# Dummy products on TensorE in the places where it would wait, in a two-layer decoder on one core

**Profiler page.** One profiled execution on the slowest core, in us unless ns is written; L12 is line 12 of the kernel. 1 busy time (PEld: TensorE's weight loads), 2 busy tenths in 40 slices (PEclk: granted clock), 3 DMA queues, 4 the chain that ended last, 5 costly groups with the idle time before them and its releaser, 6 DMA issues. The chain is left out here.

```text
span 2047.4 us, 38731 instructions
## 1 busy us (share of the span) xinstructions
PE 1831.2 (89%) x15222; PEld 986.6 (48%) x15222; DVE 1349.0 (66%) x2353; ACT 1131.6 (55%) x1657; POOL 968.3 (47%) x1021
## 2 busy tenths in 40 slices
PE   7987999889999999999999999999994695888688
PEld 3476888756663333333333333333332593666444
DVE  1445777775668999999999999997102444565522
ACT  2261566555425777677777767777771453555311
POOL 1011455469505878787787878788780100000000
PEclk9998999989999999999999999999996757899789
DMA  6002544557662111110111101100101005533000
GB/s 213 0 1 53 128 121 117 129 146 174 194 188 68 21 23 24 24 24 13 24 24 23 24 13 23 24 1 6 47 27 58 3 1 144 202 132 132 1 1 9
DMA packets 103179, 132.20 MB, mean 65 GB/s; under 512 B 8879, under 2 KB 94707, under 8 KB 102644
## 3 DMA queue, kind: packets, MB, share of 16 engines
q1 hardware_dynamic: 102148, 128.39, 22.9%
q10 hardware_dynamic: 864, 1.51, 0.3%
HBM read 89.78 MB, written 38.55 MB: 63 GB/s over the span
## 5 line engine op out<-in xcount | busy, mean ns | idle before, releaser
L1124 DVE TENSOR_REDUCE c_top<-c_ps 128x1 f32<-128x500 f32 x1344 | 827.9, 671 | 85.1 <-PE c_ps L872 38.0
L792 POOL TENSOR_SCALAR c_values<-c_values 125x896 f16<-125x896 f32 x768 | 719.8, 937 | 268.6 <-ACT c_values L1340 235.2
L1340 ACT ACTIVATE c_values<-c_ps 125x896 f32<-125x896 f32 x768 | 660.7, 915 | 240.1 <-PE c_ps L949 239.8
L961 PE MATMUL c_ps<-c_values,c_total 125*32 125x448 f32 x3072 | 369.7, 552 | 1.5 <-POOL c_values L792 1.5
L872 PE MATMUL c_ps<-kx,c_qx 64*128 64x500 f16 x1152 | 315.9, 386 | 24.4 <-DVE c_top L1124 14.8
L949 PE MATMUL c_ps<-c_qx,kx 64*125 64x448 f16 x1536 | 252.9, 362 | 4.1 <-ACT c_values L1340 3.9
L872 PEld LDWEIGHTS c_ps<-kx,c_qx 64*128 64x128 f16 x1152 | 82.4, 93 | 289.6 <-DVE c_top L1124 231.6
L812 PE MATMUL c_ps<-shared_w,c_rows 128*125 128x256 f32 x768 | 184.7, 384 | 0.0
L1832 DVE TENSOR_SCALAR c_clipped<-c_ps 125x896 f32<-125x896 f32 x96 | 104.0, 1089 | 91.8 <-PE c_ps L1747 90.1
L1983 POOL MEMSET f_select<- 8x1408 f32 x1 | 1.3, 1262 | 336.2 <-POOLq L66 336.2
L812 PEld LDWEIGHTS c_ps<-shared_w,c_rows 128*125 128x125 f32 x768 | 146.4, 191 | 24.5 <-issue 0.2
(11 more groups left out here) (275 smaller groups left out, 2158.1 us busy)
## 6 DMA issues: line engine op xcount, KB each, us to landing
c_rows<-in_ctx_T SPq DMA_DIRECT2D x96, 250.0 KB, 3.4
kx<-k_parts SPq DMA_DIRECT2D x192, 93.8 KB, 3.6
v<-c_halves SPq DMA_DIRECT2D x48, 265.6 KB
c_v<-v SPq DMA_DIRECT2D x8, 1593.8 KB
k_parts<-c_parts SPq DMA_DIRECT2D x48, 250.0 KB, 2.6
k_T<-c_kback SPq DMA_DIRECT2D x48, 250.0 KB, 5.7
c_kT<-k_T SPq DMA_DIRECT2D x8, 1500.0 KB
f_wgu<-in_f_Wgu SPq DMA_DIRECT2D x2, 1408.0 KB, 10.7
```

The costliest lines, as they stand in the source:

```text
L792: nc.gpsimd.tensor_scalar(probs[:, n % SLOTS], expo[:, n % SLOTS], ROUND_AT, 1.0, ALU.add, ALU.mult).then_inc(s["rounded"], 1)
L961: nc.tensor.matmul(ps[32 * g:32 * g + 32, 3, 0:TOKENS], total[:], expo[:, n % SLOTS, g % 2, :], start=(at == 0), stop=False, skip_group_ch ...
L1124: nc.vector.tensor_reduce(top[:, pair % 2, tile, at:at + 1], ring(n)[:, 0:BLOCK], AX.X, ALU.max)\
L1340: nc.scalar.activation(expo[:, n % SLOTS], ps[0:KP, 4 + 2 * (n % 2):6 + 2 * (n % 2), 0:TOKENS], ACT.Exp, scale=UNSCALE, bias=LN255).then_i ...
```

**Starting point.**

| what | number |
|---|---|
| median of 3 runs (lowest, highest) | 2044.66 us (2041.24, 2046.41) |
| the profiled execution: its own time, its span | 2049.54 us, 2047.4 us |
| mean granted PE clock | 0.932 |
| PE, DVE, ACT, POOL busy over the span | 89%, 66%, 55%, 47% |
| 0 to 176 us | self attention, layer 0 |
| 176 to 1564 us | cross attention, layer 0 |
| 1574 to 1605 us | MLP, layer 0 |
| 1605 to 1699 us | self attention, layer 1; output projection L1566, 16 products: 5.29 us at 1685.54 |
| 1699 to 1946 us | cross attention, layer 1; first scores at 1721.58, after the load of c_v; L1779, 16 products: 5.90 us |
| from 1952 us | experts, layer 1; first product L1995 at 1951.92, L2009 (8 products) 6.34 us, then 3.27 us |
| end of cross attention, layer 0 | PE waits 4.76 us for its rows at 1547.53; projection L1034, 16 products: 6.35 us |
| output projection L367 of layer 0, 16 of its products | 3.62 us |
| MLP: first products L1425, L1430 | 3.16 us, 5.28 us |
| layer 1 self attention: q and k products L1539 | 8.79 us for 16 |
| PE's wait for the last normalisation of cross attention, layer 1 | 14.06 us |

**Reference program.**

```python
def _layernorm(x, axis=-1, eps=1e-05):
    m = jnp.mean(x, axis=axis, keepdims=True)
    v = jnp.var(x, axis=axis, keepdims=True)
    return (x - m) / jnp.sqrt(v + eps)

def _L1_attn_ref(x, Wq, bq, Wk, bk, Wv, bv, Wo, bo):      # 16 heads of 16, 8 sequences of 56
    ...
    attn = jnp.einsum('bhqd,bhkd->bhqk', q, k) / jnp.sqrt(jnp.float32(HEAD_DIM))
    attn = attn + alibi
    attn = jnp.where(causal, attn, jnp.finfo(jnp.float32).min)
    p = jax.nn.softmax(attn, axis=-1)
    out = jnp.einsum('bhqk,bhkd->bhqd', p, v).transpose(0, 2, 1, 3).reshape(Bx, Tx, C)
    return out @ Wo + bo

x = _layernorm(x + _L0_attn_ref(x, ...), axis=-1)
x = _layernorm(x + _L0_xattn_ref(x, ctx_2048, ...), axis=-1)
x = _layernorm(x + _L0_ffn_ref(x, ...), axis=-1)
x = _layernorm(x + _L1_attn_ref(x, ...), axis=-1)
x = _layernorm(x + _L1_xattn_ref(x, ctx_2048, mask, ...), axis=-1)
x = _layernorm(x + _L1_ffn_ref(x, ...), axis=-1)
```

**Modification.** A new helper issues n products of a 128 x 128 fp16 identity with itself, repeated to 512 columns, into a PSUM bank that nobody reads. No wait stands before them. They are put before the wait for each normalisation but the last (20, 20, 24, 20 and 60 of them), at the start of three blocks (15 in cross attention of layer 0, 10 in the MLP, 10 in the experts), before the context of cross attention of layer 0 (20), between steps of the MLP (4 and 4), after the projections of self attention (22) and of cross attention (24) of layer 1, before the output projection of self attention (4), and three of them at the end of every one of the 19 turns of the attention loop of layer 1. Layer 0's loop gets none.

```diff
@@ -94,6 +94,12 @@
...
+def keep_busy(nc, k, bank, n):
+
+    for _ in range(n):
+        nc.tensor.matmul(bank, k.ident_h[:], bcast(k.ident_h[:].unsqueeze(1), [128, 4, 128]), start=True, stop=True)
+
+
@@ -131,7 +137,9 @@
...
-def norm_tensor(nc, pe, k, s, xT_psum):
+def norm_tensor(nc, pe, k, s, xT_psum, spare=None, fill=20):
+    if spare is not None:
+        keep_busy(nc, k, spare, fill)
     pe.wait_ge(s["x_ready"], 1)
@@ -141,7 +149,7 @@
...
-def attention_tensor(nc, pe, k, s, score_operands, value_product, sc, pt, o):
+def attention_tensor(nc, pe, k, s, score_operands, value_product, sc, pt, o, spare=None):
@@ -171,6 +179,8 @@
...
             last.then_inc(s["o_ready"], 1)
+        if spare is not None:
+            keep_busy(nc, k, spare, 3)
@@ -367,7 +377,7 @@
...
                 last.then_inc(s["y"], 1)
-                norm_tensor(nc, pe, k, s, ps[:, 0:2, 0:TOKENS])
+                norm_tensor(nc, pe, k, s, ps[:, 0:2, 0:TOKENS], ps[:, 4, :])
@@ -794,6 +804,7 @@
...
             def _(pe):
+                keep_busy(nc, k, ps[:, 7, :], 15)
                 pe.wait_ge(cs["ones"], 1)
@@ -1025,6 +1036,7 @@
...
                 fold_groups(PAIRS - 1)
+                keep_busy(nc, k, ps[:, 7, :], 20)
                 pe.wait_ge(s["ctx"], 1)
@@ -1034,7 +1046,7 @@
...
                 last.then_inc(s["y"], 1)
-                norm_tensor(nc, pe, k, s, ps[:, 4:6, 0:TOKENS])
+                norm_tensor(nc, pe, k, s, ps[:, 4:6, 0:TOKENS], ps[:, 7, :])
@@ -1419,6 +1431,7 @@
...
             def _(pe):
+                keep_busy(nc, k, ps[:, 7, :], 10)
                 pe.wait_ge(s["w"], 64)
@@ -1430,12 +1443,14 @@
...
                 last.then_inc(s["h1"], 1)
+                keep_busy(nc, k, ps[:, 7, :], 4)
                 pe.wait_ge(s["h1_sb"], 1)
...
                 last.then_inc(s["h2"], 1)
+                keep_busy(nc, k, ps[:, 7, :], 4)
                 pe.wait_ge(s["h2_sb"], 1)
@@ -1448,7 +1463,7 @@
...
                 last.then_inc(s["y"], 1)
-                norm_tensor(nc, pe, k, s, ps[:, 1:3, 0:TOKENS])
+                norm_tensor(nc, pe, k, s, ps[:, 1:3, 0:TOKENS], ps[:, 7, :], 24)
@@ -1545,6 +1560,7 @@
...
                 last.then_inc(s["v"], 1)
+                keep_busy(nc, k, ps[:, 7, :], 22)
                 pe.wait_ge(s["q_heads"], C2)
@@ -1557,16 +1573,17 @@
...
-                attention_tensor(nc, pe, k, s, score_operands, value_product, sc, pt, o)
+                attention_tensor(nc, pe, k, s, score_operands, value_product, sc, pt, o, ps[:, 7, :])
                 pe.wait_ge(s["o_sbuf"], GROUPS)
                 transpose_rows(nc, k, ps[:, 0:2, 0:TOKENS], o_rows).then_inc(s["oT"], 1)
+                keep_busy(nc, k, ps[:, 5, :], 4)
                 pe.wait_ge(s["oT_sb"], 1)
...
                 last.then_inc(s["y"], 1)
-                norm_tensor(nc, pe, k, s, ps[:, 2:4, 0:TOKENS])
+                norm_tensor(nc, pe, k, s, ps[:, 2:4, 0:TOKENS], ps[:, 5, :])
@@ -1718,6 +1735,7 @@
...
                 last.then_inc(s["q"], 1)
+                keep_busy(nc, k, ps[:, 5, :], 24)
                 pe.wait_ge(s["zero"], 1)
@@ -1779,7 +1797,7 @@
...
                 last.then_inc(s["y"], 1)
-                norm_tensor(nc, pe, k, s, ps[:, 2:4, 0:TOKENS])
+                norm_tensor(nc, pe, k, s, ps[:, 2:4, 0:TOKENS], ps[:, 5, :], 60)
```

**Outcome.** The kernel now needs 0.96% less time.

The changed kernel took 2025.11 us (median of 4 runs, 2022.19 to 2027.49), the kernel before 2045.51 us beside it: ratio 0.9904, 95% interval 0.9882 to 0.9926, so about 19.6 us less. 2018 us had been forecast, in a range of 2008 to 2036. The profiled execution has a span of 2025.1 us against 2047.4, and a mean granted PE clock of 0.967 against 0.932.

The account below looks back on a forecast made before the run. The prediction took layer 1's attention loop to be bound by PE at the lower clock, with PE slowed after waits elsewhere too. Gains from the loop, projections, transposes and MLP came to 27 us: 2018 us, range 2008 to 2036.

Parts of the forecast that it names:

- the main term: Layer 1's attention loop: bound by PE at clock 0.50; dummies in each turn and the wait ahead hold 1.00, giving 12 us.
- the loop's turns: Layer 1's attention loop: a turn takes about 2.75 us against some 3.75, so 12 turns give back 12 us.
- the MLP: The MLP's first products were to gain 3 us from the faster clock.
- the experts: Start of the experts: ten dummies delay ready products by 4.4 us, about what the faster clock returns.
- the projection behind it: End of layer 1's attention loop and its projection: 5.29 us against 3.62 for layer 0's like products, giving 3 us more.
- The price of a dummy: Each dummy product costs 0.22 us at the upper level, about 0.44 at the lower; 20 fill 4.4 of a 5.04 us wait.
- The transposes and projections: Transposes behind waits fall from 1.75 to about 0.95 us, 4 us in all; layer 0's cross attention end projection gives 2.6.
- the q, k and v products of layer 1: Layer 1's self attention: the q and k products were to give about 2.5 us.
- the start of layer 0's cross attention: Dummies at this block's start might change the time by 1 us either way.
- The strongest way to a slower kernel: Dummies don't lift the clock: 19 turns lose 25 us, fills overrun by 4 and 12; about 2085 us; slower had chance 0.06.

**Why the prediction was right.**

The kernel got faster by 19.6 us (0.9904, interval 0.9882 to 0.9926); 27 us were forecast, in a range of 9 to 37. The direction and the mechanism of the main term held, the size of several terms did not. In the two profiles the terms that the forecast names come to about 17 us in place of 27: the loop's turns gave 8.0 where 12 were forecast, the MLP lost 1.8 where 3 of gain were forecast, and the experts lost 1.4 where nothing was. Another 5 us of the 22.3 by which the profiles differ come from stretches that the sum had at nothing, 1.8 of them ahead of the first dummy. So it is in part luck that the total came as near as it did.

- **The main cause is the clock of PE in layer 1's attention loop.** The forecast said that layer 1's attention loop is bound by PE at the lower of its two levels and that dummies in every turn, with more in the wait ahead of it, would let it hold the upper one. In the profiles the loop's granted clock went from 0.56 to 1.00 and its length from 60.26 to 50.28 us. With the three dummies a turn alone, and no others anywhere, the kernel took 2030.25 against 2041.06 us (0.9942), which is 11.8 us and more than half of the gain. With all the dummies but these it took 2036.22 us (0.9973), and its loop 60.36 us, no shorter than before. What it is in the dummies that keeps the clock up (their width, their type, or that they stand where PE would wait) no run tells apart.
- **What keeps the clock there is the work in the turns, not the filled wait ahead of the loop.** The forecast counted on both. Without the dummies in the turns the loop was entered at 1.00 and fell to 0.50 after 9 us; with them alone it was entered at 0.50, rose to 1.00 within 5 us and held it. With one dummy a turn in place of three it fell for 10 us, rose, and fell again at the end, and the kernel took 2023.76 us, the same within the interval. In the kernel before it rose as well, by the fourth scores (8 products in 0.95 us), but fell back with the sixth (1.81 us). The Trainium skill, in "TensorE: Matmul & The Clock Gate", section "What's actually happening", says that the low clock is the default and that activity releases it. The rises after the idle wait, with dummies and without, agree. Its table there gives the low level to an idle engine and the high one to a busy one, and here the measurement differs and decides: without the dummies in the turns PE was recorded busy for 49.67 of 50.30 us and stayed at 0.50.
- **The turn was estimated too short.** 2.10 us at the upper clock plus 0.66 for three dummies gave 2.75 us against 3.75, and a gain of 12 us over 12 turns. From the sixth scores to the sixteenth and last, ten turns took 37.46 us before and 29.13 after (2.91 each), so each gave 0.83 us: 8.3 in place of 12, and 8.0 with the first turns. (The sixteenth scores' own turn, slow as well, is counted with the end of the loop below.) The dummies cost what was expected (0.64 for three). What was left out is that PE, once fast, waits for ScalarE's copy of the transposed probabilities, 0.51 us in every second turn. The first turns, which had been at the upper clock in part before, became 0.3 us longer. The rest of the loop, from the sixteenth scores on, became 1.9 us shorter, and the projection behind it fell from 5.29 to 3.71 us: 3.5 for the two, where 3 were forecast.
- **The price of a dummy was right** (0.22 us at the upper clock, about 0.44 at the lower). Twenty took 4.48 us in a wait of 5.04 us, and sixty took 13.11 in one of 14.06. Start to start they are 0.22 us at the upper clock, and ten at the lower took 4.38 us. The same page of the Trainium skill, section "Wait — 56ns, not 53.3ns?", gives 215.7 and 426.7 ns for a product of 512 columns; these rows agree with both.
- **The transposes and projections came out as summed.** Five times the transposes of a normalisation fell from 1.75 to between 0.93 and 0.99 us (3.9 in all, 4 forecast), the projection at the end of layer 0's cross attention from 6.35 to 3.71 (2.6 forecast), and the q, k and v products of layer 1 gave 2.55 us where 2.5 were forecast for q and k.
- **The MLP went the other way: 3 us gained were forecast, 1.8 were lost.** The ten dummies at its start ran in 3.94 us, then PE waited 2.27 us for the weights, and the products behind were back at the lower clock for most of their time: 5.62 us, no less than the 5.28 of before. In three other traces with the same ten dummies they took 4.67 to 4.71 us. The first 0.48 us of the loss go with the load of the weights, which let the first product start 6.24 us after the block's start, against 5.66 before; why it came later isn't shown, and what those ten dummies are worth stays open. The 24 dummies ahead of its normalisation were to fit the wait of 5.49 us; part of them ran at the lower clock, they took 7.04 us, and the transposes came 1.32 us late. In a run with 14 instead of 24 the stretch from the product with the mixed rows to these transposes took 6.97 us, 0.46 of it for that product's own longer run, against 7.84 with 24 and 6.52 before.
- **The experts lost 1.4 us where no change was forecast.** The forecast put the delay by ten dummies at the lower clock (4.4 us, measured 4.38) equal to what the faster clock returns. It returned 1.5 us in the first products and 1.4 in the next ones, and of the 1.4 not all is due to the dummies: these products took 6.34 us before, 4.97 with the ten dummies, and 5.28 and 4.92 in two traces without them. The whole stretch took 11.25 us with them, 9.85 before, and 8.82 with the other dummies kept and these ten left out.
- **At the start of layer 0's cross attention the faster clock was worth nothing**, as half expected: PE ran ahead and then waited 2.13 us for the rows that it loads.

The strongest way to a slower kernel, a clock that stays down under the dummies, did not come true in the loop. At the starts of the MLP and of the experts the dummies themselves ran at the lower level for nearly all of their time, and the clock rose only behind them. The forecast put that way at about 2085 us, with one fill of 20 overrunning its wait; by its own prices three fills of 20 (3 x 3.8 us) and the one of 24 (5.1 us) overrun theirs, which makes about 2098.

**What to carry to other kernels.**

Look at the granted clock of each stage beside PE's busy share: a stage where PE is "100% busy" at 0.50 is not at its limit. Here three dummy products inside its turns were worth 11.8 us, and 22 in the wait ahead of it did not shorten it at all. Keep the dummies shorter than the wait they stand in, with room for some of them to run at the lower clock (24 that take 5.3 us at the upper one took 7.04 here), and put none ahead of products that could start at once. With one dummy a turn instead of three, a turn was 0.2 us shorter, but the clock dipped twice and the kernel was no faster (2023.76 us).

**What the runs showed of the hardware that was not expected.**

- PE stayed at granted clock 0.50 for 50 us with 49.67 of 50.30 us recorded busy, in a loop of small fp32 products without dummies, and never rose by itself. The same loop with dummies held 1.00 at 44.90 of 50.28 us busy: the recorded busy share does not tell which level is granted.
- Layer 0's attention loop, which the change doesn't touch, can lose the clock as well, but it got it back by itself. In the profile of before PE ran at the lower level from about 98 to 105 us and at the upper one from then on. Its timeline from the first turn without a wait (scores, transposes, value products, and the next scores):

```profile
101.35 1.70 PE L153 MATMUL a_ps<-a_kT,a_qpair 128*112 128x112 f32 x8
102.84 0.95 PE L162 MATMUL a_ps<-ident,prob_a 112*112 112x112 f32 x4
103.59 1.73 PE L359 MATMUL a_ps<-probT_a,a_v 112*128 112x112 f32 x8
105.16 0.95 PE L153 MATMUL a_ps<-a_kT,a_qpair 128*112 128x112 f32 x8
```

  The same stage of layer 1, with value products of 16 columns in place of 112, did not rise in 50 us. Why the one rises and the other doesn't, no run shows.
- That dip is not in the profile after, which shows 1.00 from 100 to 110 us against 0.75 before. Up to the dip the profile of before was 0.55 us ahead, so it accounts for all of the 1.77 us by which the traces differ before the first dummy, and differences of 1 to 2 us between two single profiles are not to be put down to a change.
